# Issuing the stores of the transposed ternary weights from GpSimd's DMA queue in place of SyncE's

## The edit

The store of `stage` to the HBM scratch tensor is issued by GpSimd (a software queue) and no longer by SyncE (a hardware queue). Its wait, its semaphore and its destination stay as they are. The same line serves all three passes, so 36 stores move (16 + 16 + 4). The float32 loads stay on SyncE.

```diff
@@ -476,7 +476,7 @@
                     if (bi - 1) not in evac_tok:
                         emit_evac(bi - 1)
                     t_ev = ST("scalar")
-                    t_st2 = sch.dma("sync", "stage_st",
+                    t_st2 = sch.dma("gpsimd", "stage_st",
                                     lambda h, rp_=rp: h.dma_start(
                                         out=wTv[:, :, rp_ * 256:(rp_ + 1) * 256], in_=stage[:]),
                                     waits=[t_ev])
```

## What the kernel has to compute

```python
def _L0_attn_ref(x, Wd, bd, a_log, b_param, Wo, bo):   # x: [8, 2048, 1024]
    delta = softplus(einsum('btd,ed->bte', x, Wd) + bd)
    a_pos = softplus(a_log) + 0.0001                    # [1024, 16]
    # scan over t: state = exp(-dt * a_pos) * state + dt * b_param * x_t ; y_t = state.sum(-1)
    return einsum('btd,ed->bte', y, Wo) + bo

def _weight_quant(w):
    scale = 1.0 / clip(mean(abs(w)), 1e-05)
    return clip(round(w * scale), -1.0, 1.0) / scale
def _bitlinear(x, w):
    return einsum('bsi,oi->bso', _act_quant(x), _weight_quant(w))
# ffn: _bitlinear(silu(_bitlinear(x, w_gate)) * _bitlinear(x, w_up), w_down)
#      w_gate, w_up: [4096, 1024], w_down: [1024, 4096], float32

x = x + layernorm(_L0_attn_ref(layernorm(x), ...))
x = x + layernorm(_L0_ffn_ref(layernorm(x), ...))
```

## Baseline

| | us |
|---|---|
| median of 3 runs (lowest, highest) | 3980.15 (3977.05, 3980.26) |
| profiled execution, its own time | 3995.9 |
| its span, slowest core (all cores) | 3994.2 (3941.3 to 3994.2) |
| busy: TensorE / VectorE / ScalarE / GpSimd | 1288.6 / 1501.8 / 1436.1 / 267.7 |
| `w_gate` and `w_up` pass 2, about 1095 to 1626 | 531 |
| `w_down` pass 2, about 1692 to 1938 | 246 |

### Its profile

The page is one execution under the profiler, slowest core; times in us unless marked ns, Lnnn a source line. Parts: engine busy times, 40 slices in busy tenths (PEclk is TensorE's granted clock), DMA queues, the critical chain, the costliest instruction groups (busy, mean ns, idle before and its releaser), DMA issues.

```text
span 3994.2 us, 25422 instructions; the slowest of 8 cores (3941.3 to 3994.2 us)
## 1 busy us (share of the span) xinstructions
PE 1288.6 (32%) x5181; PEld 533.7 (13%) x5260; DVE 1501.8 (38%) x2048; ACT 1436.1 (36%) x2046; POOL 267.7 (7%) x443
## 2 busy tenths in 40 slices
PE   1121111200011111212672531562642735518463
PEld 0100000000000000000231210221211312203221
DVE  0005656479900000100057894266612467031500
ACT  2653544333344444455332334332223223132201
POOL 0001122123300000000010220000000000000000
PEclk9975555655555555655675766785666866658666
DMA  4042222100022223023320101220110310113111
GB/s 67 0 168 95 74 78 91 21 11 0 1 94 95 95 95 93 31 87 116 127 95 0 48 27 43 64 95 0 49 67 14 102 43 32 42 42 110 49 47 48
DMA packets 164346, 245.36 MB, mean 61 GB/s; under 512 B 6113, under 2 KB 121058, under 8 KB 160098
## 3 DMA queue, kind: packets, MB, share of 16 engines
q1 hardware_dynamic: 159906, 235.07, 17.8%
q0 software_dynamic: 4288, 8.65, 1.4%
HBM read 218.80 MB, written 33.55 MB: 63 GB/s over the span
## 4 chain that ended last, share of the span: by engine, by line
DVE 23%; PE 23%; ACT 20%; DMA 15%; issue 11%; POOL 5%; ACTq 1%; DVEq 1%; SPq 0%; POOLq 0%
DVE s_sig L291 10%; PE pD L1055 7%; POOL s_state L265 5%; PE pU L936 5%; PE pG L928 4%; DMA s_td<-tdT 4%; DVE s_sig L298 4%; DMA wu_b<-wu 3%; DMA wg_b<-wg 3%; PE ptD L1014 2%; ACT s_h L1021 2%; DVE s_ytmp L315 2%; DVE s_qs L963 2%; DMA wdn_b<-wdn 2%; PE pW L726 1%
## 5 line engine op out<-in xcount | busy, mean ns | idle before, releaser
L284 ACT ACTIVATE s_abar<-s_dyq,s_nega 128x512 f32<-128x512 bf16 x512 | 369.4, 722 | 631.8 <-DVE s_sig L291 486.7
L291 DVE TENSOR_TENSOR_SCAN s_sig<-s_abar,s_state,s_lnf 128x512 bf16<-128x512 f32 x384 | 492.7, 1283 | 103.5 <-ACT s_abar L284 63.9
L1055 PE MATMUL pD<-s_td,s_h 128*128 128x512 bf16 x1000 | 379.6, 558 | 227.6 <-DMA s_td<-tdT 218.3
L928 PE MATMUL pG<-s_tg,s_dyq 128*128 128x512 bf16 x980 | 390.6, 399 | 83.6 <-DVE s_h L958 80.6
L936 PE MATMUL pU<-s_tu,s_dyq 128*128 128x512 bf16 x1024 | 408.3, 399 | 22.3 <-DMA s_tu<-tuT 15.7
L265 POOL TENSOR_TENSOR s_state<-s_sig,s_onesp 128x1 bf16<-128x1 bf16 x384 | 249.2, 649 | 1692.4 <-ACT s_abar L284 908.6
L315 DVE SCALAR_TENSOR_TENSOR s_ytmp<-s_sig,s_bprm,s_ytmp 128x512 bf16<-128x512 bf16 x448 | 336.3, 751 | 47.8 <-DVE s_sig L291 0.9
L958 DVE TENSOR_TENSOR s_h<-s_gtmp,pU 128x512 bf16<-128x512 bf16 x128 | 88.0, 687 | 551.4 <-ACT s_gtmp L950 551.4
L732 DVE TENSOR_TENSOR attnC<-pW,s_borep 128x512 bf16<-128x512 f32 x16 | 11.1, 692 | 583.0 <-PE pW L726 582.7
L950 ACT ACTIVATE s_gtmp<-pG,s_r1g 128x512 bf16<-128x512 f32 x128 | 88.0, 687 | 355.8 <-PE pU L936 213.9
L1055 PEld LDWEIGHTS pD<-s_td,s_h 128*128 128x128 bf16 x1024 | 132.3, 133 | 474.1 <-issue 456.2
(11 more groups left out here) (167 smaller groups left out, 1687.1 us busy)
## 6 DMA issues: line engine op xcount, KB each, us to landing
wg_b<-wg SPq DMA_DIRECT2D x32, 1024.0 KB, 6.3
wu_b<-wu SPq DMA_DIRECT2D x32, 1024.0 KB, 6.2
wdn_b<-wdn SPq DMA_DIRECT2D x32, 1024.0 KB, 5.6
s_tg<-tgT SPq DMA_DIRECT2D x64, 512.0 KB, 3.5
s_tu<-tuT SPq DMA_DIRECT2D x64, 512.0 KB, 5.1
s_td<-tdT SPq DMA_DIRECT2D x64, 512.0 KB, 3.7
tgT<-wg_stage SPq DMA_DIRECT2D x16, 512.0 KB, 3.5
tuT<-wu_stage SPq DMA_DIRECT2D x16, 512.0 KB, 3.5
```

What stands on the lines that cost most here:

```text
L284: lambda h, d=dc, n_=n, p=pa: h.activation(out=s_abar[:, p, :], in_=delta_view[:, d, t0:t0 + QT], func=AF.Exp, scale=s_nega[:, d, n_:n_ + 1]),
L291: lambda h, d=dc, c_=col, p=pa, s=ps: h.tensor_tensor_scan(s_sig[:, s, :], s_abar[:, p, :], lnT_view[:, d, t0:t0 + QT], s_state[:, c_:c_ + 1],
L928: h.matmul(pGs[c_][:], q1T_view[:, k, t_ * 128:(t_ + 1) * 128], s_tg[:, wp, k4_, :], start=(k == 0), stop=(k == KC - 1)),
L1055: lambda h, c_=c, k=kc, p=par, s_=sub, f=hf: h.matmul(pDs[c_][:, f * 512:(f + 1) * 512], q2T_view[:, c_, k, :], s_td[:, p, s_, f * 512:(f ...
```

## On the chip

The edit saved 4.2% of the run time.

| | before | changed |
|---|---|---|
| median of 8 runs, us (lowest, highest) | 3980.2 (3976.6, 3985.34) | 3813.1 (3807.34, 3819.23) |
| ratio to before (95% interval) | | 0.9581 (0.957 to 0.9591) |
| span of the slowest core, us | 3994.2 | 3811.5 |

The change saves 167 us, where 119 us were forecast, and the time lies just under the range.

What follows compares the result with a forecast made beforehand. Pass 2 was taken as a ScalarE chain, idle while loads stand behind a waiting store on SyncE; 104 us from w_gate and w_up plus 15 from w_down give 119 off 3980, so 3861 us, 8 times in 10 between 3815 and 3925.

Steps and rivals of the forecast that it cites:

- what bounds the stretch: Pass 2: a chain on ScalarE with nothing beside it, idle 7.04 us of a 17.05 us w_gate round awaiting its load.
- how many rounds gain: 12 of 16 rounds in w_gate and 12 in w_up gain; the first four loads of each pass gain nothing.
- the first mis-sized term: w_gate and w_up: GpSimd store lands in 6 us, 2.7 us new wait; 4.3 us saved per round, 104 us over 24.
- the second mis-sized term: w_down: of the 14.22 us wait at each of three round boundaries, 5 us saved, 15 us in all.
- later stages: After the preparation passes: later stages start earlier by the time saved and are otherwise as before.
- The rival that ended slower: Software queue's store takes the Wo load's 15.3 us; each of 24 rounds loses 5 us, near 4110 us; slower 0.07.

## Looking back

### Why the gain was forecast and came out 48 us larger

**The main cause.** Before, ScalarE stood idle for 7.04 us in a round of w_gate, and for 15.28 us at a round boundary of w_down, because SyncE, which takes its instructions in order, held the next load behind a store that waited for the round's last eviction. With the store on GpSimd the loads run ahead over the round boundaries, and a round of w_gate fell from 17.05 to 11.12 us (17.1 to 11.4 on average). Of the mean span over eight cores, 143.9 us came off w_gate and w_up and 30.3 off w_down, and the median time fell by 167 us. Two runs pin it down. With the changed kernel's loads held back until the previous round's last eviction, the kernel took 3929.0 us, so most of the gain was gone. With the store left on SyncE and the loads merely written ahead of it, it took 3782.1 us. So the order in SyncE's program is the cause, and a second queue isn't needed.

**Right: what bounds the stretch, and how many rounds gain.** The forecast was that 12 rounds each in w_gate and w_up gain, since the first four loads of a pass wait for ScalarE's latest instruction. The trace has 12 waits for the store, 24.4 us in all, in each of those two passes, and 136 us of the 143.9 came off those 24 rounds.

**Wrong, the first mis-sized term: the store's landing on GpSimd.** The prediction put it at 6 us, with loads in flight beside it, and so the new wait for the stage buffer at 2.7 us and the saving at 4.3 us in each of 24 rounds, 104 us. It landed in 3.8 us, and the new wait is 1.06 us (1.89 less the 0.83 that ScalarE had waited there for TensorE). The round shown saves 5.9 us, the 24 rounds on average over eight cores 5.7 us, 136 in all. Of the other 8 us of the 143.9, 2.9 are the mark that moved, and the rest came off the rounds that don't run ahead, which the prediction put at nothing. The 6 us is what a store takes when a load starts just ahead of it: with the loads held back, load and store went out 0.46 us apart and the store took 6.4 us. But in the changed kernel the load leaves in mid-round, 3.15 us ahead of the store, and the store is hardly slower than the 3.5 us it took on SyncE. Where loads do start with a store in the changed kernel, it took 6.6 and 9.4 us (the second and third store of w_gate). The prediction asked whether a load would be in flight, and not when it would have started. It also left out that GpSimd begins the store 0.53 us after the eviction, which by itself lengthens the wait. That this term is on the path was right: with the store delayed by 1.10 us, ScalarE's wait grew by 1.07 and the two stretches by 27 us.

The Trainium skill, "DMA: Bandwidth & Descriptors", section "Anatomy of one DMA — SWDGE (gpsimd) path", gives a fit of 2.0 us plus the bytes over 436 GB/s. An estimate by that page is 3.2 us for 512 KB. The trace's 3.8 us is nearer to it than the 6 us of the prediction; with a load starting alongside, 6.4 us, the fit doesn't hold.

**Wrong, the second mis-sized term: w_down.** The prediction counted 5 us saved of a wait of 14.22 us at each of three round boundaries, 15 us in all. The 2 MB store did take long, 13.7 to 14.2 us, but ScalarE had some 10 us of quantizing to do under it, so only 3.80 and 4.47 us stayed at the two boundaries shown. Over the three boundaries ScalarE had waited 42.7 us for loads, and now waited 12.8 us for the store: 29.9 us less, against 30.3 measured. Most of that needs no running ahead: with the loads held back, 22.1 of the 30.3 us were saved already, since a load that went out ahead of the 2 MB store and not behind it was waited for 6.2 to 6.6 us instead of up to 15.28. With only w_gate and w_up moved the kernel took 3841.2 us and w_down's stretch stayed within 2.6 us, so the two parts simply add.

**Left out of the prediction: a part of the gain that needs no running ahead.** With the loads held back, 58 of the two stretches' 174 us remained, 35.5 in w_gate and w_up and 22.1 in w_down. There a load is no longer issued after a store in its own queue, and in w_gate ScalarE waited 5.88 us for it instead of 7.04. For the rounds that run ahead, the prediction's sum had this in its 7.04 us without naming it. Whether the second queue or the load's going first did it wasn't separated; the reordered kernel shows only that one queue is enough.

**Right: later stages.** What follows the last store of w_down took 2042.3 us before and 2037.7 after (2041.3 in a second trace of the changed kernel).

**The rival that ended slower**, a store of 15.3 us as for the load of Wo, did not come. Wo's load moves 2048 KB and was no measure for a store of 512 KB, which took 3.8 us. For the 2 MB stores of w_down, 13.7 to 14.2 us, it wasn't far off, but those come only at three boundaries, and most of their time lies under ScalarE's work.

### What to carry to other kernels

When an engine waits for a load although buffers are free, look at what stands ahead of that load in the program of the issuing engine: a store that waits for the end of the round undoes the ring. Writing the loads ahead of the store on the same queue was better here than moving the store to another engine (by 29 us on one chip), so try the order first. To size a DMA beside others, ask when the others start, and take off the work that the waiting engine still has under it.

### What the hardware showed beyond that

- The two queues cut the same stores differently. Ahead the page of the kernel before, then that of the changed kernel (packets, MB, share):

```profile
q1 hardware_dynamic: 159906, 235.07, 17.8%
q0 software_dynamic: 4288, 8.65, 1.4%
```

```profile
q1 hardware_dynamic: 110178, 209.91, 16.4%
q0 software_dynamic: 11008, 33.82, 3.7%
```

  The hardware queue lost 49728 packets, the software queue gained 6720. 49728 is 32 x 1024 + 4 x 4096, one for each run of 512 bytes, and 16 for each of 36 stores; 6720 is 32 x 128 + 4 x 512 with the same 16. So by this count the software queue's packets were eight runs, 4 KB, each. The stores weren't faster for it (3.8 us against 3.5).
- The issue on GpSimd took 0.89 us for a store of 512 KB and 1.69 us for one of 2 MB, against 0.37 and 0.38 on SyncE. The first began 0.53 us after the eviction that it waited for, where SyncE's began 0.07 us after it.
- On GpSimd the 2 MB store took 13.7 to 14.2 us with loads beside it and 10.7 us as the last of its pass, on SyncE 9.1 to 10.4 us in the kernel before.
- The Trainium skill, "DMA: Bandwidth & Descriptors", section "Issuing engines are not separate DMA queues", says that issuing from several engines at once saves only the sequencer's time for starting a DMA, usually small next to the DMA itself. The reordered kernel agrees that a second queue isn't needed: on one queue it took 3782.1 us, with two 3813.1. But where the sequencer also waits, as here, what a second engine saved was not small: 17.05 us a round fell to 11.12.
